# Laying x^T out in one run of memory per piece, dropping TensorE's warm-up and signalling x's scale ahead of its product

## The diff under test

The host lays x^T out piece by piece, so that each of the six loads reads one run of memory; the sizes of the pieces, their places in SBUF and their order stay. The twelve transposes of the identity ahead of the first product go. `scale_ready` for x is now signalled by the reciprocal that makes `sx`; the product `fraw` is made by ScalarE, after its first high part of x.

```diff
-WARM_UP = 12
@@ tensor
             pe.wait_ge(ident_ready, 1)
-            for n in range(WARM_UP):
-                nc.tensor.transpose(row_ps[0][:, n % (BANK // P) * P:(n % (BANK // P) + 1) * P], ident[:], ident[:])
-
             left_first_half()
@@ scalar
             for n, (h, c0, c1) in enumerate(x_pieces):
-                nc.scalar.dma_start(xT32[:, h, c0:c1, :], xT[h, :, c0:c1, :]).then_inc(x_loaded[n], DMA)
+                start = (h * DC + c0) * P * BANK
+                piece = xT[start:start + (c1 - c0) * P * BANK].rearrange("(p c n) -> p c n", p=P, c=c1 - c0)
+                nc.scalar.dma_start(xT32[:, h, c0:c1, :], piece).then_inc(x_loaded[n], DMA)
@@
                 if n < RAW:
                     split_x(1, n)
+                if n == 0:
+                    nc.scalar.activation(fraw[:], sx[:], ACT.Identity, scale=wscale[:, WL:WL + 1]).then_inc(fraw_ready, 1)
+                    act.wait_ge(fraw_ready, 1)
@@ vector
             shared_top("x", xtop[:])
-            link(scale_from(sx[:], xtop[:], xtmp[:]))
-            nc.vector.tensor_tensor(fraw[:], wscale[:, WL:WL + 1], sx[:], ALU.mult).then_inc(scale_ready, 1)
+            scale_from(sx[:], xtop[:], xtmp[:]).then_inc(scale_ready, 1)
             dve.wait_ge(scale_ready, scales["x"])
@@ host
+    def x_by_pieces(rows):
+        blocks_of_x = rows.reshape(N // BANK, BANK, D // P, P).transpose(0, 3, 2, 1)
+        pieces = [blocks_of_x[0][:, c:c + 1] for c in range(D // P)]
+        pieces += [blocks_of_x[1][:, c:c + 2] for c in range(0, D // P, 2)]
+        return np.ascontiguousarray(np.concatenate([piece.reshape(-1) for piece in pieces]))
...
-        "xT": np.ascontiguousarray(x[core].reshape(N // BANK, BANK, D // P, P).transpose(0, 3, 2, 1)),
+        "xT": x_by_pieces(x[core]),
```

More of the change, by code:

```diff
@@ L217, in program @@
         x_hi = [signal(f"x_half{h}_hi") for h in range(HALVES)]
+        fraw_ready = signal("fraw_ready")
         w_hi = signal("w_hi")
```

## The computation

```
z_l = h @ W_lang.T;  z_g = h @ W_grav.T;  v = h @ W_V.T          # h = x, 1024 x 512 per core
zn  = z_l / max(norm(z_l), EPS)
A_l = max(zn @ zn.T, 0) * not_eye
d2  = max(sq + sq.T - 2 * z_g @ z_g.T, 0);  A_g = exp(-d2 / (2 sigma^2)) * not_eye
K_l, K_g = the rows of A_l, A_g below the diagonal, each divided by its sum
K   = w * K_l + (1 - w) * K_g
y   = layernorm(x + (K @ v) @ W_O.T)
```

## Baseline

| what | value |
|---|---|
| time, median of 3 runs | 199.88 us (199.76 to 200.57) |
| profiled execution: its own time | 200.4 us |
| profiled execution: span of the slowest core (core 5) | 198.7 us |
| spans of the eight cores | 196.1 to 198.7 us |
| TensorE busy | 182.5 us (92%) |
| VectorE busy | 148.1 us (75%) |
| GpSimd busy | 95.1 us (48%) |
| ScalarE busy | 62.4 us (31%) |
| chain that ended last | TensorE 64%, VectorE 25%, DMA 4%, ScalarE 4% |

### Profiler output for the unedited kernel

The page is one execution under the profiler, slowest core; times in us unless marked ns, Lnnn a source line. Parts: engine busy times, 40 slices in busy tenths (PEclk is TensorE's granted clock), DMA queues, the critical chain, the costliest instruction groups (busy, mean ns, idle before and its releaser), DMA issues.

```text
span 198.7 us, 2839 instructions; the slowest of 8 cores (196.1 to 198.7 us)
## 1 busy us (share of the span) xinstructions
PE 182.5 (92%) x1078; PEld 101.1 (51%) x1078; DVE 148.1 (75%) x270; ACT 62.4 (31%) x103; POOL 95.1 (48%) x115
## 2 busy tenths in 40 slices
PE   5399969998999999999999999989999999998990
PEld 4134414443444489745664665545565663543570
DVE  0360789789792218998899779899979899988343
ACT  0200562772552214023205224233323233343320
POOL 1000695093000000035399756277876989698721
PEclk9999999999999999999999999999999999999999
DMA  4979939930000000000000000003920001010141
GB/s 109 235 290 220 308 105 369 327 153 0 2 0 3 0 0 3 3 0 2 0 0 3 0 0 0 3 2 56 254 111 3 0 0 53 20 66 22 58 153 53
DMA packets 5852, 14.85 MB, mean 75 GB/s; under 512 B 720, under 2 KB 976, under 8 KB 5712
## 3 DMA queue, kind: packets, MB, share of 16 engines
q1 hardware_dynamic: 4976, 12.59, 20.5%
q10 hardware_dynamic: 864, 2.10, 3.7%
HBM read 12.58 MB, written 2.10 MB: 74 GB/s over the span
## 4 chain that ended last, share of the span: by engine, by line
PE 64%; DVE 25%; DMA 4%; ACT 4%; issue 2%; POOLq 0%; DVEq 0%; POOL 0%
PE banks L439 20%; PE banks L401 17%; PE banks L515 16%; PE banks L539 6%; DMA xT<-xT 4%; DVE wpart L795 3%; DVE a_row L1014 2%; PE banks L497 2%; DVE xs L850 2%; ACT xs L648 1%; DVE zl L842 1%; DVE sq L930 1%; DVE xpart L795 1%; DVE wvo L834 1%; ACT wg L653 1%
## 5 line engine op out<-in xcount | busy, mean ns | idle before, releaser
L439 PE MATMUL banks<-zg 128*128 128x128 f16 (+3 forms) x216 | 25.0, 272 | 0.0
L439 PE MATMUL banks<-zl 128*128 128x128 f16 (+3 forms) x216 | 24.9, 272 | 0.0
L515 PE MATMUL banks<-vo,wg 128*128 128x512 f16 (+1 forms) x120 | 21.9, 336 | 1.0 <-issue 1.0
L401 PE MATMUL banks<-wvo,xs 128*128 128x512 f16 x96 | 22.5, 379 | 0.1
L515 PE MATMUL banks<-vo,wl 128*128 128x512 f16 x96 | 22.0, 379 | 0.0
L401 PE MATMUL banks<-xs,wg 128*128 128x512 f16 x96 | 21.0, 379 | 0.0
L539 PE MATMUL banks<-xT,low_l 128*128 128x512 f32 x32 | 17.3, 697 | 4.0 <-DMA xT<-xT 4.0
L439 PEld LDWEIGHTS banks<-zl 128*128 128x128 f16 x216 | 16.3, 98 | 8.1
L439 PEld LDWEIGHTS banks<-zg 128*128 128x128 f16 x216 | 16.4, 100 | 7.2
L1222 POOL TENSOR_TENSOR norm<-sq,half 128x8 f32<-128x8 f32 x1 | 1.7, 1667 | 38.1 <-DVE sq L930 38.1
L1165 POOL TENSOR_TENSOR rmask<-mask,rn_b 128x896 f32<-128x896 f32 (+6 forms) x7 | 9.7, 1379 | 14.7 <-DVE low_l L991 9.9
(11 more groups left out here) (150 smaller groups left out, 327.9 us busy)
## 6 DMA issues: line engine op xcount, KB each, us to landing
mask<-adj SPq DMA_DIRECT2D x1, 4096.0 KB, 25.4
xs<-x SPq DMA_DIRECT2D x1, 2048.0 KB, 11.3
y<-xs SPq DMA_DIRECT2D x7, 256.0 KB, 2.0
xT<-xT ACTq DMA_DIRECT2D x4, 256.0 KB, 9.2
low_l<-WlT SPq DMA_DIRECT2D x4, 256.0 KB, 8.4
xT<-xT ACTq DMA_DIRECT2D x2, 512.0 KB, 10.2
low_l<-Wg_blocks SPq DMA_DIRECT2D x2, 512.0 KB, 5.2
low_l<-Wv SPq DMA_DIRECT2D x2, 512.0 KB, 8.4
```

Of the source, the lines that this page charges most:

```text
L401: last = nc.tensor.matmul(out, left(a, c), right(b, c), start=(n == 0), stop=(n == len(passes) - 1))
L439: last = nc.tensor.matmul(gram[k][:, place], z[k][:, l, c, tokens], z[k][:, r, c, others], start=(c == 0 and n == 0), stop=(c == DC - 1 an ...
L515: last = nc.tensor.matmul(out, left[:, a, j, :], vo[:, b, j, cols], start=(n == 0), stop=(n == len(passes) - 1))
```

## Timing with the edit

New time over old: 0.9865, so faster.

| what | before | after |
|---|---|---|
| time, median of 4 runs each | 199.91 us | 197.37 us (196.72 to 197.87) |
| ratio, 95% interval | | 0.9865 (0.9824 to 0.9906) |
| profiled execution: its own time | 200.4 us | 197.0 us |
| its span on the slowest core | 198.7 us (core 5) | 194.9 us (core 1) |
| TensorE's first product, by core | 7.2 to 8.6 us | 4.2 to 6.0 us |

The kernel became 2.5 us faster, twice what was forecast.

The account below looks back on a forecast made before the run. The prediction took the kernel to be bound by x^T's first piece landing, then TensorE, then a VectorE-ScalarE-TensorE chain. Its sum was 199.9 - 1.05 - 0.2 = 198.6 us, range 197.4 to 199.9 us.

Parts of the forecast that it names:

- Where the kernel is bound at the start: Before the change acts: first the landing of x^T's first piece, then TensorE, then a chain VectorE to ScalarE to TensorE.
- The layout: Loads of x^T: sources side by side, packet sizes kept; first piece may land earlier than 8.3 us, worth 0.2 us.
- The earlier signal: ScalarE's first high part of x starts about 1.17 us earlier, nearly closing TensorE's first wait; 1.0 to 1.1 us saved.
- milder rival: VectorE's first low part meets the GpSimd subtraction that held fraw and pays the same: 199.5 us; no separate chance given.
- The transposes: TensorE's warm-up, followed by 4 us idle: removing it counted 0, with up to 0.4 us loss on some core.
- strongest way to the other side: Clock depends on warm-up: first 20 products some 2 us longer on the slowest core, 200.9 us; no separate chance given.

## Looking back

### Why the prediction missed, and what the change did

The main cause of the gain is the layout of x^T. With that part alone the kernel took 197.3 us, a ratio of 0.9867 (0.9821 to 0.9912), against 0.9865 (0.9824 to 0.9906) with all three parts. In the old layout the runs of 2 KB that one load of x^T reads lay 8 KB apart. With the same loads and 10 KB from run to run the time was 197.85 us, with 16 KB 200.07 us. So it isn't that the runs touch: the pitch of 8 KB held up the first loads, and W_lang^T's beside them. What in the memory makes it so stays open.

- **Where the kernel is bound at the start: right.** The prediction named the landing of x^T's first piece, then TensorE, then the chain of the scale. The first product started at 7.2 to 8.6 us before and at 4.2 to 6.0 us after, and from there the time follows.
- **The layout, put at 0.2 us "since no row shows more": the step that failed.** The layout alone gave about 2.7 us (0.0133 of 200.13 us; the interval is 1.8 to 3.6 us). The prediction looked at packet sizes, which did not change, and took an unchanged size for an unchanged cost. The traces of before had a hint: x^T's first piece took 7.5 us on core 5, while W_lang^T's, of the same 256 KB, stored in one run and issued at the same moment, took 5.9 us. On the other seven cores that gap was 0.5 to 1.3 us. It was a sign that x^T's loads paid for something that their size doesn't explain, though not the size of the gain, which was larger because both loads came forward: with the layout alone core 5's first pieces took 3.4 and 3.1 us.
- **The earlier signal, put at 1.05 us: the first part of the mechanism was right, the way to the end was not.** The prediction let ScalarE start on x before its scale was multiplied with W_lang's, and counted on the saved wait reaching the end. With this part alone the kernel took 199.65 us, 0.4 us less (ratio 0.9979, 0.9958 to 1.0001, so not clear of the noise). TensorE's wait of 1.27 us ahead of the second half of z_l went, the wait of 0.65 us behind it grew only to 0.8 us, and up to there 1.04 us were gained. (ScalarE's first high part does not start as the float32 products end, as the prediction has it, but ends then: 24.74 to 25.46 us, the products 25.52.) But only 0.68 us reached the next product with W_grav: VectorE's run from its first low part of x to the maximum of W_grav took 7.14 us in place of 6.61, and TensorE waited 0.30 us more for that maximum. The prediction's milder rival, that the low part would pay what the product had paid, was true in part: the first low part took 0.88 us in place of 0.78, the third 1.18 in place of 0.74. And the time outside the span of the slowest core grew by 0.4 us, 2.1 against 1.7, in each kernel with the new signal; no row of the kernel before shows that term, and its cause stays open.
- **The transposes, put at 0: right.** Without them alone the kernel took 199.93 us, a ratio of 1.0006 (0.9986 to 1.0026). The prediction's strongest way to the other side, a slow stretch of TensorE that grows by 2 us without them, did not come: without them the first 20 products took 10.2 to 11.9 us, 10.5 to 11.9 before. (Its price of 200.9 us left out the 0.2 us of the layout; on the forecast of 198.6 us it is 200.6.) With the new layout, where the products follow sooner, the transposes put back gave 196.91 us against 197.37, which the noise covers. The Trainium skill, page "TensorE: Matmul & The Clock Gate", Part 1, has the engine start throttled and activity release it. The windows of core 3 before agree on the release: after 4.2 us of idling PEclk, the granted clock, fell to 0.50 (1.2 GHz), and with the products running it rose to 1.00 (2.4 GHz) at 12 us. For the start, where the record reads 1.00 before any activity, see the last section. Columns are us, length, PE busy (x instructions), PEclk, DMA share, GB/s.

```profile
7.00:8.00 1.00, 0.00 (x0) 1.00 0.93 248
8.00:9.00 1.00, 0.43 (x1) 0.77 1.05 191
9.00:10.00 1.00, 1.00 (x2) 0.50 0.92 236
10.00:11.00 1.00, 1.00 (x2) 0.50 1.03 395
11.00:12.00 1.00, 1.00 (x2) 0.52 1.04 420
12.00:13.00 1.00, 1.00 (x4) 1.00 1.04 426
```

The sum of the prediction was 1.25 us, the measured gain is 2.5 us: one term too small by 2.5 us, another too large by 0.6 us. The parts alone add to 3.1 us (2.7 and 0.4); the intervals, some 0.8 us to either side, don't tell that from 2.5.

### What to carry to other kernels

Where the first load gates everything, look at the address pitch of its rows and not only at packet sizes, and compare its landing with that of an equal load issued at the same moment. A pitch of 8 or 16 KB between shorter runs was slow here and 10 KB was not; such a pitch is worth a run with padding, which costs nothing but memory. When a saving moves one engine's work deeper under another engine's, don't count the whole of it: here 0.68 of 1.04 us were left one stage later; and on eight cores count only what the slowest core gets, as the transposes put back shortened the mean span by 0.6 us and the time by nothing that stands clear of the noise.

### What was not expected of the hardware

- A pitch of 8 KB between the 2 KB runs of a load, on all eight cores at once, put off the first landing: on the mean of the cores it took 7.0 us at 8 KB, 4.9 us at 10 KB and 4.3 us with the runs side by side. At 16 KB it was 6.1 us and varied most, 4.1 to 8.2 us by core. Loads in flight beside it were put off too: W_lang^T's median went from 8.4 to 7.0 us (slowest cores before and after) without a change to them.
- A VectorE product of one element per partition took 1.15 us while GpSimd was subtracting, and 0.16 us for one of the same form later on. GpSimd's work alone isn't the reason: the three one-element instructions just ahead of it, during the same subtraction (24.04 to 28.97 us), took 0.15 to 0.16 us. They read one tile from SBUF, the slow product two. The low parts of x, which stretched when the signal came earlier, read two tiles from SBUF beside the scale; the drains and maxima, which did not, one. No run here tests that rule by itself.

```profile
24.60 0.15 DVE L790 TENSOR_SCALAR xtmp<-xtop 128x1 f32<-128x1 f32 x1
24.78 0.15 DVE L791 TENSOR_SCALAR xtmp<-xtmp 128x1 uint32<-128x1 uint32 x1
...
24.97 0.16 DVE L792 RECIPROCAL sx<-xtmp 128x1 f32<-128x1 f32 x1
```

- The granted clock can read 1.00 where the engine is at half rate. On core 5 before, the windows from 8 us on show 1.00 throughout (columns as above), yet 4 float32 matmuls start in 2 us at first and 6 later; the weight loads (PEld, LDWEIGHTS) between them come 0.86 us apart and take 0.34 us up to 14 us, and come 0.43 us apart and take 0.19 us behind that. On core 3 the same two figures go with a granted clock of 0.50 and of 1.00 (last fence). The spacing of the instructions is the surer sign.

```profile
12.00:14.00 2.00, 2.00 (x4) 1.00 0.70 284
...
16.00:18.00 2.00, 2.00 (x6) 1.00 1.11 273
```

```profile
12.82 0.34 PEld L539 LDWEIGHTS banks<-xT,low_l 128*128 128x128 f32 x1 [0.52 <-issue]
13.68 0.34 PEld L539 LDWEIGHTS banks<-xT,low_l 128*128 128x128 f32 x1 [0.52 <-issue]
...
16.24 0.19 PEld L539 LDWEIGHTS banks<-xT,low_l 128*128 128x128 f32 x1 [0.24 <-issue]
16.67 0.19 PEld L539 LDWEIGHTS banks<-xT,low_l 128*128 128x128 f32 x1 [0.24 <-issue]
```

```profile
10.41 0.34 PEld L539 LDWEIGHTS banks<-xT,low_l 128*128 128x128 f32 x1 [0.52 <-issue]
...
12.47 0.19 PEld L539 LDWEIGHTS banks<-xT,low_l 128*128 128x128 f32 x1 [0.24 <-issue]
```
